# Row gathers moved into setup and the first groups, another order in the prologue, and a loop over groups written out

**Trace summary.** The page is one execution under the profiler, slowest core; times in us unless marked ns, Lnnn a source line. Parts: engine busy times, 40 slices in busy tenths (PEclk is TensorE's granted clock), DMA queues, the critical chain, the costliest instruction groups (busy, mean ns, idle before and its releaser), DMA issues. The chain is left out here.

```text
span 2953.6 us, 54709 instructions
## 1 busy us (share of the span) xinstructions
PE 2693.5 (91%) x20242; PEld 1883.9 (64%) x20242; DVE 2767.7 (94%) x1662; ACT 2189.4 (74%) x3950; POOL 2618.9 (89%) x923
## 2 busy tenths in 40 slices
PE   1799999999998989898999999999989899949999
PEld 1566767667676767676767667666767676734443
DVE  6899999999999999999999999999999999967776
ACT  2769796978787887878796969787878878634443
POOL 2699999999999999999999999999999998945453
PEclk9899999999999999999999999999999999979999
DMA  4002020201010110202020202010110102026664
GB/s 138 1 2 87 2 87 2 87 2 62 27 58 30 39 49 4 85 2 88 2 87 2 87 2 87 2 58 30 50 38 25 63 2 86 1 104 224 217 223 170
DMA packets 43563, 178.07 MB, mean 60 GB/s; under 512 B 7273, under 2 KB 9073, under 8 KB 35122
## 3 DMA queue, kind: packets, MB, share of 16 engines
q1 hardware_dynamic: 29714, 136.36, 12.6%
q10 hardware_dynamic: 11552, 37.85, 3.9%
q0 software_dynamic: 2048, 0.53, 0.5%
HBM read 106.01 MB, written 67.63 MB: 59 GB/s over the span
## 5 line engine op out<-in xcount | busy, mean ns | idle before, releaser
L422 POOL TENSOR_TENSOR s_hs<-s_hs,cbc 128x2048 f32<-128x2048 f32 x512 | 2306.8, 4552 | 70.4 <-DVE s_hs L797 63.5
L797 DVE TENSOR_TENSOR_SCAN s_hs<-da,slot 128x1024 f32<-128x1024 f32 x1024 | 2255.8, 2264 | 32.6 <-PE slot L628 24.2
L509 ACT ACTIVATE da<-dtt,s_aneg 128x508 f32<-128x508 f32 x2048 | 1282.7, 706 | 25.8 <-DVE s_hs L797 23.5
L628 PE MATMUL slot<-diag,u_tok 64*128 64x256 f32 x8192 | 1175.4, 406 | 111.7 <-DVE s_hs L797 104.8
L657 PE MATMUL yp<-s_ident,s_hs 128*128 128x128 f32 x8192 | 1119.1, 280 | 13.5 <-POOL s_hs L422 12.6
L657 PEld LDWEIGHTS yp<-s_ident,s_hs 128*128 128x128 f32 x8192 | 884.7, 142 | 313.7 <-issue 252.1
L628 PEld LDWEIGHTS slot<-diag,u_tok 64*128 64x128 f32 x8192 | 713.3, 188 | 386.5 <-DVE s_hs L797 228.4
L948 POOL TENSOR_TENSOR w<-v,m 128x1024 f32<-128x1024 f32 x64 | 150.5, 2352 | 180.6 <-DVE m L1095 180.6
L459 ACT ACTIVATE ez<-pp,knee 128x1024 f32<-128x1024 f32 x64 | 71.2, 1112 | 252.5 <-PE pp L665 252.5
L529 ACT ACTIVATE diag<-id,bmat 128x64 f32<-128x64 f32 x1024 | 250.4, 335 | 0.0
L1023 PE MATMUL acc<-s_wq,qt 128*128 128x512 bf16 x1024 | 244.3, 382 | 0.0
(11 more groups left out here) (153 smaller groups left out, 1326.3 us busy)
## 6 DMA issues: line engine op xcount, KB each, us to landing
cbc<-c_scratch SPq DMA_DIRECT2D x64, 1024.0 KB, 4.7
h_scratch<-h2o SPq DMA_DIRECT2D x16, 2048.0 KB, 7.3
h_in<-h_scratch ACTq DMA_DIRECT2D x64, 512.0 KB, 4.4
out_h<-o SPq DMA_DIRECT2D x64, 512.0 KB, 4.2
s_hs<-in_ffn_wT ACTq DMA_DIRECT2D x8, 512.0 KB, 9.2
s_eraw<-in_lora_down,s_idcur POOLq DMA_INDIRECT x64, 3.6
s_wst<-part SPq DMA_DIRECT2D x6, 129.5 KB
c_scratch<-ct SPq DMA_DIRECT2D x16, 32.0 KB, 1.6
```

What stands on the lines that cost most here:

```text
L422: nc.gpsimd.tensor_tensor(h, h, cbc[:, 4 * n:4 * n + 4, :].rearrange("p n (b t) -> p b n t", b=GB), ALU.mult).then_inc(p_ready, 1)
L509: m = nc.scalar.activation(da[:, gi % NDA, :, i, 1:SEQ], dtt[:, (k // 2) % 2, k % 2, :].rearrange("p (b t) -> p b t", b=GB)[:, :, 1:SEQ], ...
L628: m = nc.tensor.matmul(to[:, :, half * HALF:(half + 1) * HALF], ut[rows, (k // 2) % 2, 2 * pr + half, (k % 2) * P:(k % 2 + 1) * P], diag[r ...
L797: nc.vector.tensor_tensor_scan(hs[:, u % NHS, :], da[:, (u // 2) % NDA, 2 * (u % 2):2 * (u % 2) + 2, :, :].rearrange("p b n t -> p (b n t) ...
```

**Starting point.**

| what | value |
|---|---|
| median of three runs (lowest, highest) | 2954.75 us (2953.77, 2954.93) |
| the profiled execution's time, by its span | 2953.6 us |
| VectorE busy | 2767.7 us, 94% |
| TensorE busy | 2693.5 us, 91% |
| GpSimd busy | 2618.9 us, 89% |
| ScalarE busy | 2189.4 us, 74% |
| start of the first scan, end of the last | 89.33 us, about 2599 us |
| stretch 540 to 840 us: VectorE, TensorE, GpSimd, ScalarE busy | 295.05, 282.16, 294.26, 242.79 us of 300 |
| transfers of instructions, two queues | 2.57 MB and 0.75 MB for 54,709 instructions |

**Task.**

```python
def reference(x, lora_down, lora_up, A_log, D, x_proj_w, dt_proj_w, dt_proj_b, weight, bias):
    h = einsum('bsr,rd->bsd', lora_down[x], lora_up)          # 64 sequences x 128 tokens x 1024
    xn = layernorm(h)
    xp = einsum('bld,rd->blr', xn, x_proj_w)                  # 32 for dt, 16 for B, 16 for C
    dt = softplus(xp[..., :32] @ dt_proj_w.T + dt_proj_b)
    dA, dBx = exp(dt[..., None] * -exp(A_log)), dt[..., None] * B[:, :, None, :] * xn[..., None]
    # scan over the tokens: s = dA_t * s + dBx_t; y_t = s . C_t
    h = h + y + D * xn
    z = layernorm(h)
    q, qs = fp8_e4m3(z / (max|z| / 448)), max|z| / 448        # one scale for the whole tensor
    return h + (q @ fp8(weight.T)) * (qs * wscale) + bias
```

**Change tried.** All 64 row gathers get their own place in a larger buffer: 20 are issued in setup, 16 at the end of GpSimd's prologue, and the last 28 in groups 0 to 6, four a group. A copy on ScalarE (`rows_out`) brings the four blocks of a group to `ecur`, from which all later jobs read; the copy of the indices on GpSimd is gone. In the prologue, ScalarE's weight scalings are spread among the other jobs, one exponential job and two of eight diagonals come ahead of the first group's stream, and VectorE rounds six weight blocks ahead of the first maximum. The loop over groups is written out. Behind the scan stage, the table of the square root is loaded ahead of the last outputs, and the parts of the bias are made one step later.

```diff
@@ -53,10 +53,8 @@
...
 LAG = 6
-TURN = 7
-assert (GROUPS - 2) % TURN == 0
 NDA, NHS = 4, 8
-CHAIN = 15
+CHAIN = 14
 
@@ -65,17 +63,18 @@
...
 ACT_UT = {6: 1, 14: 2, 21: 3, 27: 4}
-ACT_ET, ACT_E, ACT_VAR, ACT_R, ACT_C = 3, 8, 10, 15, 16
+ACT_ROWS, ACT_ET, ACT_E, ACT_VAR, ACT_R, ACT_C = 4, 3, 8, 10, 15, 16
 ACT_Y = {1: 6, 5: 7, 9: 0, 13: 1, 17: 2, 21: 3, 25: 4, 29: 5}
...
 DVE_FAR = {10: 0, 11: 1, 12: 2, 13: 3}
-POOL_GATHER = {1: (0, 1), 2: (2, 3)}
+SETUP_ROWS, PROLOGUE_ROWS = 20, 36
+POOL_GATHER = {1: 0, 2: 1, 5: 2, 6: 3}
 ACT_B = 29
 ACT_DIAG = {31: (0, 1), 0: (2, 3), 1: (4, 5), 2: (6, 7)}
-POOL_SPLIT, POOL_RSTD = 4, 9
+POOL_SPLIT, POOL_RSTD = 3, 9
 
@@ -153,12 +152,11 @@
...
             pool.wait_ge(idx_ok, 1)
-            nc.gpsimd.tensor_copy(s["idcur"][:, :], s["idx"][:, 0:GB]).then_inc(s["pool_chain"], 1)
-            pool.wait_ge(s["pool_chain"], 1)
-            for b in range(GB):
+            for b in range(SETUP_ROWS):
                 nc.gpsimd.indirect_dma_start(
                     out=s["eraw"][:, b, :], out_offset=None, in_=d["lora_down"],
-                    in_offset=bass.IndirectOffsetOnAxis(ap=s["idcur"][:, b:b + 1], axis=0)).then_inc(s["gathered"], 16)
+                    in_offset=bass.IndirectOffsetOnAxis(ap=s["idx"][:, b:b + 1], axis=0)
+                ).then_inc(s["gathered"] if b < GB else s["rows_in"], 16)
 
@@ -272,6 +270,7 @@
...
         sem = lambda name: ctx.enter_context(nc.semaphore(name))
+        ecur = sb("ecur", [P, GB, RANK], FP32)
         esc = sb("esc", [P, GB, RANK], FP32)
@@ -319,11 +318,8 @@
...
 
-            body(0, False)
-            with engine.Fori(0, (GROUPS - 2) // TURN) as i:
-                for j in range(TURN):
-                    body(i * TURN + (j + 1), False)
-            body(GROUPS - 1, True)
+            for g in range(GROUPS):
+                body(g, g == GROUPS - 1)
 
@@ -358,15 +354,11 @@
...
         def _(pool):
-            def ids_job(ahead):
-                pool.wait_ge(pool_chain, ahead * CHAIN)
-                nc.gpsimd.tensor_copy(idcur[:, :], s["idx"][:, bass.ds(ahead * GB, GB)]).then_inc(pool_chain, 1)
-
-            def gather(b):
+            def gather(b, landed):
 
...
                     out=eraw[:, b, :], out_offset=None, in_=d["lora_down"],
-                    in_offset=bass.IndirectOffsetOnAxis(ap=idcur[:, b:b + 1], axis=0)).then_inc(gathered, 16)
+                    in_offset=bass.IndirectOffsetOnAxis(ap=s["idx"][:, b:b + 1], axis=0)).then_inc(landed, 16)
 
@@ -384,13 +376,12 @@
...
             def split_job(ahead):
-                pool.wait_ge(gathered, ahead * (16 * GB) + 16 * GB)
-                pool.wait_ge(e_full, ahead)
-                split(eraw[:, :, :], 0, ahead, 1)
+                pool.wait_ge(rows_ok, ahead + 1)
+                split(ecur[:, :, :], 0, ahead, 0)
 
...
 
-                at = ahead * CHAIN + 4
+                at = ahead * CHAIN + 3
                 pool.wait_ge(var_ready, ahead + 1)
@@ -406,11 +397,11 @@
...
                 pool.wait_ge(pool_chain, at + 7)
-                nc.gpsimd.tensor_tensor(esc[:, :, :], eraw[:, :, :], var[:, 4, :].unsqueeze(2).to_broadcast([P, GB, RANK]),
+                nc.gpsimd.tensor_tensor(esc[:, :, :], ecur[:, :, :], var[:, 4, :].unsqueeze(2).to_broadcast([P, GB, RANK]),
                                         ALU.mult).then_inc(pool_chain, 1)
...
                 pool.wait_ge(r_full, ahead)
-                split(esc[:, :, :], 1, ahead, 12)
+                split(esc[:, :, :], 1, ahead, 11)
 
@@ -424,15 +415,11 @@
...
                 for gi in range(GRANULES):
-                    if gi == min(POOL_GATHER) and not last:
-                        pool.wait_ge(pool_chain, g * CHAIN + (CHAIN + 1))
                     cmul(g, gi)
...
                         continue
-                    if gi == min(POOL_GATHER) - 1:
-                        ids_job(g + 1)
-                    for b in POOL_GATHER.get(gi, ()):
-                        gather(b)
+                    if gi in POOL_GATHER and PROLOGUE_ROWS + g * GB < BATCH:
+                        gather(PROLOGUE_ROWS + g * GB + POOL_GATHER[gi], rows_late)
                     if gi == POOL_SPLIT:
@@ -446,6 +433,8 @@
...
             rstd_job(0)
+            for b in range(SETUP_ROWS, PROLOGUE_ROWS):
+                gather(b, rows_mid)
             groups(nc.gpsimd, body)
@@ -468,6 +457,20 @@
...
                 nc.scalar.activation(ut[:, side, :, :], pp[:, :].rearrange("p (r c) -> p r c", r=4), ACT.Copy).then_inc(ut_ready, 1)
+
+            def rows_out(ahead):
+
+                if static(ahead, 0):
+                    act.wait_ge(gathered, 16 * GB)
+                else:
+                    act.wait_ge(e_full, ahead)
+                if static(ahead, 1):
+                    act.wait_ge(s["rows_in"], 16 * (SETUP_ROWS - GB))
+                if ahead == SETUP_ROWS // GB:
+                    act.wait_ge(rows_mid, 16 * (PROLOGUE_ROWS - SETUP_ROWS))
+                if ahead == PROLOGUE_ROWS // GB:
+                    act.wait_ge(rows_late, 16 * (BATCH - PROLOGUE_ROWS))
+                nc.scalar.activation(ecur[:, :, :], eraw[:, bass.ds(ahead * GB, GB), :], ACT.Copy).then_inc(rows_ok, 1)
 
@@ -552,12 +555,13 @@
...
             def body(g, last):
+                first = static(g, 0)
                 for gi in range(GRANULES):
-                    exp_a(g, gi)
-                    first = static(g, 0)
+                    if not (first and gi < 2):
+                        exp_a(g, gi)
                     if gi == ACT_ET and not first:
                         et_turn(g)
-                    if gi in ACT_DIAG and gi < GRANULES - 1 and not first:
+                    if gi in ACT_DIAG and gi < GRANULES - 1:
                         for i in ACT_DIAG[gi]:
@@ -576,6 +580,8 @@
...
                         continue
+                    if gi == ACT_ROWS:
+                        rows_out(g + 1)
                     if gi == ACT_E:
@@ -588,23 +594,35 @@
...
 
+            def scale_weight(k):
+
+                nc.scalar.activation(hs[:, k, :], hs[:, k, :], ACT.Copy, scale=s["winvr"][:, 0:1]).then_inc(wscaled, 1)
+
             nc.scalar.preload_act_table_set("natural_log_exp_and_others")
-            for k in range(KT):
-                nc.scalar.activation(hs[:, k, :], hs[:, k, :], ACT.Copy, scale=s["winvr"][:, 0:1]).then_inc(wscaled, 1)
+            rows_out(0)
+            scale_weight(0)
             et_out(0, 0)
             variance_out(0)
+            for k in range(1, 5):
+                scale_weight(k)
             act.wait_ge(const_ok, 1)
...
             ct_out(0)
+            scale_weight(5)
             softplus(0)
+            for k in range(6, KT):
+                scale_weight(k)
+            act.wait_ge(zero_ok, 1)
+            exp_a(0, 0)
             u_out(0, 0)
-            et_turn(0)
             b_out(0)
             act.wait_ge(id2_ok, 1)
-            for i in range(K_UNITS):
-                diagonal(0, i)
-            act.wait_ge(zero_ok, 1)
+            diagonal(0, 0)
+            diagonal(0, 1)
+            exp_a(0, 1)
+            et_turn(0)
             groups(nc.scalar, body)
+            nc.scalar.preload_act_table_set("sqrt_and_others")
             for k in (KT - 2, KT - 1):
@@ -825,7 +843,7 @@
...
                 nc.vector.tensor_tensor(eg[:, :, :], pp[:, 0:GB * RANK].rearrange("p (b n) -> p b n", b=GB),
-                                        eraw[:, :, :], ALU.mult).then_inc(eg_ok, 1)
+                                        ecur[:, :, :], ALU.mult).then_inc(eg_ok, 1)
                 dve.wait_ge(eg_ok, ahead + 1)
@@ -855,13 +873,11 @@
...
             variance(0)
-            for k in range(3):
+            for k in range(6):
                 round_weight(k)
             dt_max(0, 0)
-            round_weight(3)
             u_mul(0, 0)
-            round_weight(4)
-            for k in range(5, KT):
+            for k in range(6, KT):
                 round_weight(k)
@@ -1114,7 +1130,7 @@
...
                     constant(i, j)
-                    if static(i, 0) and j == 0:
+                    if static(i, 0) and j == 1:
                         bias_parts()
@@ -1140,14 +1156,13 @@
...
                 ("hs", [P, NHS, 2 * GT], FP32),
-                ("idcur", [P, GB], U32),
-                ("eraw", [P, GB, RANK], FP32),
+                ("eraw", [P, BATCH, RANK], FP32),
                 ("idx", [P, BATCH], U32),
...
             s[name] = ctx.enter_context(nc.sbuf_tensor("s_" + name, shape, dt))
-        for name in ("pool_chain", "gathered"):
+        for name in ("pool_chain", "gathered", "rows_in"):
             s[name] = ctx.enter_context(nc.semaphore(name))
```

(6 more changed lines are left out.)

**Outcome.** Faster: a run takes 0.53% less time than it did.

The changed kernel takes 2938.18 us (median of five runs, 2936.44 to 2940.24) against 2953.77 us before (2952.04 to 2954.93, run beside it): a ratio of 0.9947, with a 95% interval of 0.9935 to 0.9958. That is 15.6 us less. The profiled executions differ by 18.9 us (spans of 2953.6 and 2934.7 us). The runs of one kernel scatter by some 4 us, so the traces are used to place the gain and the medians to size it.

What follows compares the result with a forecast made beforehand. VectorE and GpSimd were both taken to set the pace between prologue and seam. Prologue 9, groups 10, loop 5 and seam 1 us made 25 off 2954.75 us; predicted 2929 us, range 2915 to 2943.

Steps and rivals of the forecast that it cites:

- The prologue: Before the groups: of about 17 us gained at the first scan, only about 9 us survive ScalarE's late second softplus.
- embedding path: In the prologue: one weight scaling ahead instead of eight gains this path about 5 us, partly given back to six roundings.
- six diagonals still owed: In the prologue: ScalarE still owes six diagonals, so the second softplus is late and about 9 of 17 us survive.
- The six roundings: On VectorE in the prologue: six weight roundings before the maximum give back part of the embedding path's 5 us; no separate size.
- The first scan: In the prologue: it starts near 72 us instead of 89.33 us.
- the way to a slower kernel: Setup gathers and roundings hold the first group; written-out code stalls 1 us a group: 2962 us; slower given 0.02.
- the term for the groups: GpSimd's relief shows at most 2.5 us a group: 1 to 1.5 in eight groups, about 10 us; nearly nothing earlier.
- The loop's turn: Without the loop, a 5.1 us stall in three VectorE waits goes: some 5 us with the entry.
- The seam: Behind the scan stage: hiding a table load of 1.28 us, counted as 1 us; the second rounding stays where it was.

Runs made afterwards that it cites:

- the last of sixteen: The changed kernel with 16 of the gathers in setup instead of 20, and 20 in GpSimd's prologue instead of 16: 2937.12 us, ratio 0.9941.

**Why the prediction was right in direction and range, and too large by nine microseconds.**

A gain of 25 us was forecast (2954.75 less 25 is 2929.75, put down as 2929), and 15.6 us was measured. The main cause of the gain is the new order in the prologue: alone it takes 12.7 us off (2941.15 us against 2953.89), with the first group's maximum 10.9 us earlier. The written-out loop alone takes off 5.2 us. The move of the gathers gives nothing in the groups and costs 4.4 us at the start of the scan stage. The two gains make 17.9 us, about what the changed kernel with its gathers put back has (17.6 us less than before); the changed kernel itself has 15.6. Between the traces of these two, the start costs 4.42 us and the seam, which is the same code in both, gives 1.47 back, for a reason that no run shows; from the first group's maximum to the end of the last scan both take 2487.72 us.

- The prologue was forecast at 9 us net, by an earlier embedding path, fewer diagonals in front, and six diagonals still owed ahead of the second softplus, the first one inside the groups. The mechanism was right: the first group's maximum, which waits for that softplus, moved by 10.9 us with this order alone, about half of it (95.28 us for 101.25) by the scalings spread out and about half (95.44 us) by the diagonals and exponentials put early. The gain of the embedding path, forecast at 5 us, is 6.8: with this order alone the prologue's softplus is done at 54.26 us instead of 61.01. The six roundings do give part of it back: the prologue's own maximum starts at 58.42 us instead of 61.04. The first scan was forecast near 72 us and came at 74.41; of its 14.9 us, 6.6 were left at the first group's maximum, since ScalarE is then busy with a single pause of 0.48 us and VectorE waits 4.80 us for it.
- The step that was missing is the price of the gathers in setup. I named twenty gathers that outlast VectorE's setup only as the way to a slower kernel, and put them in the sum with nothing. They start the scan stage at 33.50 us instead of 30.65, and the copy that now feeds the first split stands behind a table load of 1.28 us. With the gathers put back, the first group's maximum is 4.42 us earlier. So the 9 us forecast for the prologue were 10.9 less about 4.4, and 6.6 as measured.
- The step that failed is the term for the groups: "VectorE's own work is about 154.5 us, so at most 2.5 us of that shows", and 1 to 1.5 us in each of eight groups, 10 us in all. In the changed kernel's trace, a group takes 155.76 us with four gathers and 155.72 us without where TensorE's granted clock (1.00 is 2.4 GHz, 0.50 is 1.2 GHz) stays at 1.00 at its start, and 156.6 us with and without where it is 0.87 there: the relief of GpSimd is worth nothing that can be seen. I had read GpSimd's 294.26 busy microseconds of 300 as a bound. It wasn't one: with the gathers put back, GpSimd waits 7.3 us for VectorE between 150 and 2400 us, and without them 45.5 us, while the groups' total differs by 1.03 us. The two microseconds by which VectorE's own work falls short of the period are its waits at a group's start, for softplus on ScalarE (0.66 to 0.78 us) and for products on TensorE (0.2 to 1.4 us, the more the longer its clock is at the lower level). They add up to 2.3 us in a group with gathers (the seventh) and 2.4 us in one without (the eleventh), so GpSimd did not cause them. I had allowed for ScalarE to keep "some" of the 2.5 us; together with TensorE it kept all.
- The loop's turn was forecast at 5 us and measured 5.2, with the loop written out alone; the group that held it fell from 160.80 to 156.01 us. The Trainium skill's page "Runtime: NRT & Kernel Launch", in its section on instruction fetch mechanics, says that a taken branch to a target outside the fetched window makes the engine wait for a fetch, while straight code is fetched ahead. The traces agree: 5.1 us of waits around the turn before, and no such wait in straight code; that it was the fetch, no row shows. Nor is all of it a stop: VectorE waits 3.19 us there, and then 1.62 and 0.23 us for products of TensorE, whose granted clock is 0.51 from 1344 to 1351 us, after it stood 2.81 us.
- The seam was forecast at 1 us. Between the last scan and the first output the profile of the changed kernel saves 2.0 us, the one with the gathers put back 0.5 us, though both have the same seam (51.22 us before, 49.24 and 50.71). So 1 us is right in size, and not better known.
- The profile gives some 5 us beyond that in the groups, a term that the prediction doesn't have. It goes with TensorE's granted clock at a group's start: groups of 158 us instead of 156.6, all of them with a mean clock of 0.75 in their first 13.6 us, occur three times before, four times with the loop written out alone, and not at all after. With the gathers put back there is one, so at least two of the three go without the relief of GpSimd; whether the rest of the change removes them, or luck, no run shows. The medians hold little of it: 15.6 us, less 6.6 of the prologue, 5.2 of the turn and 1 to 2 of the seam, leaves 2 to 3 us, which is within the scatter.

**To carry to other kernels.**

An engine that is busy for 98% of a steady stretch need not bound it: look for waits of the other engines that end with it, and see whether a group of the same kernel without the work in question is shorter. Compare groups of the same granted clock: here it moved a group by 2 us, and the work in question by less than 0.1 within one trace. Work put into an idle engine of an earlier stage is not free where a barrier ends that stage; count what the last of it needs until it lands, and what stands behind the copy that now hands it on. In a prologue, follow one engine's chain to the first point at which the steady order holds, not to the first scan: 14.9 us gained there were 6.6 us at that point.

**What the runs showed of the hardware that was not expected.**

- A gather that GpSimd issues in setup holds the end of its stage far beyond its own record: the next stage began 3.08 us behind the last of twenty records, and 5.83 us behind the last of sixteen. The Trainium skill's page "Perfetto Trace Analysis", in the section on DMA instructions by GpSimd, says that such a record ends when the descriptors are made, not when the data has moved. The trace agrees: with twenty gathers the last record ends at 30.42 us, the DMA share is still 0.49 from 31.0 to 31.5 us and nil from 32.0, and the next stage starts at 33.50. Counted from the last landing, the next stage began 1.1 us later with twenty and 0.9 us later with sixteen.
- In the five kernels with the new order of diagonals, the way from the first inputs to the second maximum on ScalarE was 26.26 to 26.28 us, whatever came before: a chain with one short wait (0.48 us each time) repeats to some hundredths of a microsecond, where the whole kernel scatters by 4 us. Differences of such chains tell more than the medians did.
- TensorE's granted clock falls from 2.4 to 1.2 GHz behind some pauses of 2.7 to 2.9 us and not behind others, with the same work around them, and a group of 155.7 us (the changed kernel's, mean clock 1.00 in its first 13.6 us) is 0.6 to 0.9 us longer where that mean is 0.87; with 0.75, in other kernels, a group is some 2 us longer than with 1.00. In the kernel with only the loop written out, groups with 1.00 and with 0.75 alternate from the eighth on: 156.01, 157.88, 156.10, 157.90, 156.09, 157.93, 155.99, 157.98 us.
